# Sparse SwiGLU tiles: second matmuls with the activated values as the stationary side, in one block of four mixing layers on one core

## The chip, the cores and the metric

The kernel runs on one core of a Trainium2 chip. Its time is the device time of one launch in microseconds (us). The profile shows one execution, with the engines TensorE (PE, and PEld for its weight loads), VectorE (DVE), ScalarE (ACT), GpSimd (POOL) and SyncE (SP, which issues DMAs).

## The reference, cut to what matters

The whole computation is four layers, each a spatial mixer followed by a mixture of experts, on 2048 tokens (8 images of 16 x 16 pixels) of 64 channels. The change lies in the last mixture of experts only, a SwiGLU with 8 experts, of which each token uses 2:

```python
def _L3_ffn_ref(x, router_w, w1, w2, w3):       # w1, w3: (8, 682, 64); w2: (8, 64, 682)
    flat = x.reshape(-1, C)                      # 2048 x 64
    probs = softmax(flat @ router_w.T)
    topk_probs, topk_idx = top_k(probs, 2)       # normalised to sum 1, then scattered into gates (2048, 8)
    h1 = einsum('nc,ehc->neh', flat, w1)
    h3 = einsum('nc,ehc->neh', flat, w3)
    h = silu(h1) * h3
    y = einsum('neh,ech->nec', h, w2)
    out = einsum('ne,nec->nc', gates, y)
```

## The kernel before, in words

Only the chosen (token, expert) pairs of this layer are computed. The 4096 pairs are sorted by expert and padded to N_TILES = 39 tiles of 128 pairs, each tile with one expert. The steps for tile i, with the lines of the profile:

- GpSimd gathers the tile's rows from HBM (line 694, tile GZ, three of them, the line's `ROWS` holds the row numbers); SyncE loads the expert's 576 KB of weights (line 579, WT, six slots; a slot is free when `down_ready` says so).
- `turn(i)` on TensorE transposes the rows into bank 6 of PSUM (line 1161), and ScalarE copies them to SBUF (`copy_rows`, line 845, ZG).
- `up(i)`: 11 fp32 matmuls (lines 1172 and 1175) give the hidden values of both branches, 128 hidden units by 128 tokens each; the two branches use the upper and the lower 64 rows of the array. A fp32 matmul shows as two records in the trace.
- ScalarE applies SiLU (lines 862, 864, 865, tile SG), VectorE multiplies the branches (lines 1689, 1691, 1692, tile HH, hidden units on partitions, tokens on columns).
- `down(i)`: six fp32 matmuls over the chunks k of 128 hidden units (line 1194), with 128 x 64 of W2 as the stationary side and HH's 128 tokens streamed. Even chunks add up in partitions 0 to 63 of bank 7, odd ones in 64 to 127: two partial sums, channels on partitions.
- `take_parts(i)` on VectorE copies both sums to SBUF (line 1683, YP, three of them). `fold(i)` on TensorE (line 1203) has YP as the stationary side and streams a constant of 64 columns with two ones per column. That adds the two sums and turns them into rows of tokens, in bank 6.
- `take_rows(i)` on ScalarE copies these rows (line 851, YS, three of them); GpSimd scatters them to HBM (line 702).

After the last tile the rows are loaded again (lines 585 and 872), weighted by the gates on VectorE (line 1703), added up and transposed on TensorE (line 1229), added to X and stored. Idle turns (line 880) are matmuls whose results nobody reads, issued ahead of stages in which TensorE would stand idle.

The order on each engine is the one in which the code is written. TensorE's loop for tile i is: turn(i+1), fold(i-3), up(i), down(i-1). ScalarE's is: copy_rows(i+1), take_rows(i-3), the three SiLUs. GpSimd issues the gather of tile i, which waits for turn(i-3), and then the scatter of tile i-7. Engines wait for each other by counted semaphores, which have the names in the code.

Of the kernel before, what the change touches and what calls it, by code (L numbers as in the profile page):

```python
# [16 lines left out]
ACT = mybir.ActivationFunctionType  # L17
# [4 lines left out]
P = 128  # L22
N_IMG, C, H, W = 8, 64, 16, 16
# [29 lines left out]
SWCH = SWF + 1  # L53
# [6 lines left out]
N_TILES = (2 * N_TOK + E * (TILE - 1)) // TILE  # L60
NGK = 2 * GT
WT_W2 = W1_COLS
WT_COLS = W1_COLS + SWCH * C
WSLOTS = 6
# [18 lines left out]
D_TRI, D_PREFIX, D_ONES, D_START, D_CUM, D_IOTA, D_GROUP, D_ROWNO, D_SPARE, D_FOLD, D_END = (int(C_END) + np.cumsum(  # L83
    [0, P, P + E, P, 16, 2 * E * E, P, 2 * GT, 1, N_TILES, C])).tolist()
# [69 lines left out]
def program(nc, d, out):  # L154
    ctx = ExitStack()
    with ctx:
# [7 lines left out]
        PS = [PSA[:, i * BLK:(i + 1) * BLK] for i in range(8)]  # L164
# [34 lines left out]
        def const2(a, n):  # L199
            return CST2[:, a - int(C_END):a - int(C_END) + n]  # L200
# [73 lines left out]
        TURNS = (10, 11, 3, 7, 6, 9)  # L274
# [51 lines left out]
        WT = [arena(WT_COLS) for _ in range(WSLOTS)]  # L326
# [4 lines left out]
        HH = [arena(6 * P) for _ in range(2)]  # L331
        YP = [arena(P) for _ in range(3)]
# [12 lines left out]
        YS = [sb(f"YS{s}", [P, C]) for s in range(3)]  # L345
# [14 lines left out]
        def bank_c(i):  # L360
# [5 lines left out]
        S = {n: sem(n) for n in """  # L366
            mw_loaded mw_ready kv_clear kv_ready kv_done q_ready q_done scratch_stored vw_loaded
            key_ready sprod_ready psprod_ready sprod_used smx_ready sc_ready att_ready attp_ready asum_ready vprod_ready vprod_used pvprod_ready pvprod_used out2_ready out2_loaded0 out2_loaded1
            wb_loaded bn_ready h2_clear x2_ready x3_ready x2_done x3_done ft_ready dft_ready wa_ready h2_ready inv_ready inv_used inv_added
            zt_ready zt_copied zt_stored oh_ready cnt_ready cntb_ready rank_ready ohi_ready val_ready ohq_ready  # L370
            inv3_ready rows_ready yrows_ready eidx_ready gz_loaded0 gz_loaded1 gz_loaded2 wt_loaded0 wt_loaded1 wt_loaded2 wt_loaded3 wt_loaded4 wt_loaded5 wpack_stored zg_done zg_copied
            upa_ready upb_ready upc_ready upd_ready silu_done h3_ready down_ready yp_ready fold_ready ys_ready ys_stored0 ys_stored1 ys_stored2
            yt_loaded0 yt_loaded1 yt_ready ysum_ready out_ready
            far_in far_ready far_known vimg_loaded gen_step
            gain_ready lnb_ready l1w_loaded exp_all x_loaded const_loaded route_loaded mix_loaded conv_w_loaded setup_done
# [331 lines left out]
        def _(act):  # L707
# [32 lines left out]
            for g in range(8):  # L740
                act.wait_ge(S["conv_ready"], g + 1)
                chunk, b, hf = g // 4, g // 2 % 2, g % 2
# [97 lines left out]

            def copy_rows(i):
                act.wait_ge(S["zg_done"], i + 1)
                if i >= 4:
                    act.wait_ge(S["fold_ready"], i - 3)
                act.activation(ZG[i % 2], PS[6][:, 0:P], ACT.Copy).then_inc(S["zg_copied"], 1)  # L845

            def take_rows(i):
                act.wait_ge(S["fold_ready"], i + 1)
                if i >= 3:
                    act.wait_ge(S[f"ys_stored{i % 3}"], 16 * (i // 3))  # L850
                act.activation(YS[i % 3][:], PS[6][:, P:P + C], ACT.Copy).then_inc(S["ys_ready"], 1)

            copy_rows(0)
            for i in range(N_TILES):
                if i + 1 < N_TILES:
                    copy_rows(i + 1)
                if i >= 3:
                    take_rows(i - 3)
                if i >= 2:
                    act.wait_ge(S["h3_ready"], 3 * (i - 1))  # L860
                act.wait_ge(S["upa_ready"], i + 1)
                act.activation(SG[i % 2][:, 0:4 * P], bank_a(i)[:], ACT.Silu).then_inc(S["silu_done"], 1)  # L862
                act.wait_ge(S["upb_ready"], i + 1)
                act.activation(SG[i % 2][:, 4 * P:5 * P], bank_b(i)[:, 0:P], ACT.Silu).then_inc(S["silu_done"], 1)
                act.activation(SG[i % 2][TAIL, 5 * P:6 * P], bank_b(i)[0:SWT, P:2 * P], ACT.Silu).then_inc(S["silu_done"], 1)
            for i in range(N_TILES - 3, N_TILES):
                take_rows(i)
            for s_ in range(3):
                act.wait_ge(S[f"ys_stored{s_}"], 16 * len(range(s_, N_TILES, 3)))
            for b in range(NB):  # L870
# [6 lines left out]
        def _(pe):  # L877
            def idle_turns(n, bank):
                for _ in range(n):
                    nc.tensor.matmul(PS[bank][:], IDENT, CST[:, 0:BLK], start=True, stop=True, skip_group_check=True)  # L880
# [104 lines left out]
            for g in range(0, 8, 2):  # L985
# [5 lines left out]
                for tap in range(TAPS):  # L991
                    for hf in range(HALVES):
# [3 lines left out]
                        mm = nc.tensor.matmul(PS[(g + hf) % 4][0:CCH, :], half(CW, hf)[:, o:o + CCH], win, start=(tap == 0),  # L996
                                              stop=(tap == TAPS - 1))
# [3 lines left out]
            for n in range(E * HCH):  # L1001
                mm = nc.tensor.matmul(PS[5][:, n:n + 1], L1W[:, n * P:(n + 1) * P], LN1[0:C, n // HCH:n // HCH + 1], start=True, stop=True)
# [4 lines left out]
            for n in range(len(SHIFTS) + 2):  # L1007
                if n < len(SHIFTS):
                    pe.wait_ge(S["prd_ready"], n + 1)
                    for k in range(TAPS):  # L1010
                        mm = nc.tensor.matmul(PS[n % 3][:, 0:HPIX], IDENT, PRD[n % 3][:, k * HPIX:(k + 1) * HPIX], start=(k == 0),  # L1011
                                              stop=(k == TAPS - 1))
                    mm.then_inc(S["amp_ready"], 1)
                if n - 2 in PE_SHIFTS:
                    pe.wait_ge(S["smp_ready"], PE_SHIFTS.index(n - 2) + 1)
                    for b in range(NB):
                        mm = nc.tensor.matmul(PS[6 + b][:], IDENT, blk(PE_SMP[PE_SHIFTS.index(n - 2) % 2], b), start=(n - 2 == PE_SHIFTS[0]),
                                              stop=(n - 2 == PE_SHIFTS[-1]))
# [24 lines left out]
            for j in range(2):  # L1043
                for i in range(2):
                    mm = nc.tensor.matmul(PS[6 + j][:], QW[j][i], zq[:, i], start=(i == 0), stop=(i == 1))
# [109 lines left out]
            def turn(i):  # L1155
                pe.wait_ge(S[f"gz_loaded{i % 3}"], 16 * (i // 3 + 1))
                if i >= 1:
                    pe.wait_ge(S["zg_copied"], i)
                if i >= 5:
                    pe.wait_ge(S["ys_ready"], i - 4)  # L1160
                nc.tensor.matmul(PS[6][:, 0:P], GZ[i % 3][:], IDENT, start=True, stop=True).then_inc(  # L1161
                    S["zg_done"], 1)

# [24 lines left out]
            def down(i):  # L1188
                pe.wait_ge(S["h3_ready"], 3 * (i + 1))
                if i >= 1:  # L1190
                    pe.wait_ge(S["yp_ready"], i)
                for k in range(SWCH):
                    hf = k % 2
                    mm = nc.tensor.matmul(PS[7][hf * C:(hf + 1) * C, 0:P], WT[i % WSLOTS][:, WT_W2 + k * C:WT_W2 + (k + 1) * C],  # L1194
                                          HH[i % 2][:, k * P:(k + 1) * P], start=(k < 2), stop=(k >= SWCH - 2), skip_group_check=True)
                mm.then_inc(S["down_ready"], 1)

            def fold(i):
                pe.wait_ge(S["yp_ready"], i + 1)
                if i >= N_TILES - 4:  # L1200
                    pe.wait_ge(S["zg_copied"], N_TILES)
                    pe.wait_ge(S["ys_ready"], i)
                nc.tensor.matmul(PS[6][:, P:P + C], YP[i % 3], const2(D_FOLD, C), start=True, stop=True).then_inc(
                    S["fold_ready"], 1)

            idle_turns(TURNS[4], 5)
            pe.wait_ge(S["yrows_ready"], 1)
# [1 line left out]
            for i in range(N_TILES):  # L1209
                if i + 1 < N_TILES:  # L1210
                    turn(i + 1)
                if i >= 3:
                    fold(i - 3)
                up(i)
                if i >= 1:
                    down(i - 1)
            fold(N_TILES - 3)
            down(N_TILES - 1)
            for i in range(N_TILES - 2, N_TILES):
                fold(i)  # L1220
            idle_turns(TURNS[5], 7)

            for b in range(NB):
                for k in range(2):
# [9 lines left out]
        def _(dve):  # L1234
# [441 lines left out]
            route(3)  # L1676
            dve.wait_ge(S["h2_clear"], 3)

            def take_parts(i):
                dve.wait_ge(S["down_ready"], i + 1)  # L1680
                if i >= 3:
                    dve.wait_ge(S["fold_ready"], i - 2)
                dve.tensor_copy(YP[i % 3], PS[7][:, 0:P]).then_inc(S["yp_ready"], 1)

            for i in range(N_TILES):
                h, g = HH[i % 2], SG[i % 2]
                dve.wait_ge(S["upc_ready"], i + 1)
                dve.wait_ge(S["silu_done"], 3 * i + 1)
                dve.tensor_tensor(h[:, 0:4 * P], g[:, 0:4 * P], bank_c(i)[:], ALU.mult).then_inc(S["h3_ready"], 1)  # L1689
                dve.wait_ge(S["silu_done"], 3 * i + 3)  # L1690
                dve.tensor_tensor(h[:, 4 * P:5 * P], g[:, 4 * P:5 * P], bank_b(i)[:, 2 * P:3 * P], ALU.mult).then_inc(S["h3_ready"], 1)
                dve.tensor_tensor(h[TAIL, 5 * P:6 * P], g[TAIL, 5 * P:6 * P], bank_b(i)[TAIL, P:2 * P], ALU.mult).then_inc(
                    S["h3_ready"], 1)
                if i >= 1:
                    take_parts(i - 1)
            take_parts(N_TILES - 1)
            ch.settle()
            for b in range(NB):
                gs = slice(b * GT // NB, (b + 1) * GT // NB)
# [109 lines left out]
```

## Time and profile before

| | us |
|---|---|
| median of 3 runs | 764.53 |
| lowest and highest of them | 763.32, 765.0 |
| the profiled execution's own time | 763.04 |
| its span in the trace | 761.2 |
| TensorE busy | 663.0 (87%) |
| VectorE busy | 425.1 (56%) |
| ScalarE busy | 279.8 (37%) |
| GpSimd busy | 267.0 (35%) |

The 39 tiles take the stretch from about 625 to 744 us of the span. The busy time of TensorE is modelled: records overlap, so the length of a record (0.27 us for most here) is not what it costs; the distance from one record's start to the next one's is.

### The profile page before, as it was taken

Reading aid. Unit: us, or ns where it says so; the run is one execution under the profiler, and the core shown is the slowest. Engines: PE = TensorE matmul, PEld = TensorE weight load, DVE = VectorE, ACT = ScalarE, POOL = GpSimd, SP = SyncE. Lnnn points to the kernel's source line nnn. Section 1 sums busy time; section 2 is a strip of 40 time slices with the busy share of each in tenths; the row PEclk is TensorE's granted clock in tenths of the full one; section 3 lists DMA queues with packets and bytes.
Section 4 is the critical chain, followed back from the end, with each engine's and each line's share of the span. In section 5 each row is a group of like instructions: output and inputs, shape, how many; then the busy total and the mean of one; then the engine's idle time right before and its main releaser. Section 6 shows DMA issues by size and latency. Waiting matters only on the chain.

```text
span 761.2 us, 11501 instructions
## 1 busy us (share of the span) xinstructions
PE 663.0 (87%) x4121; PEld 363.1 (48%) x4121; DVE 425.1 (56%) x709; ACT 279.8 (37%) x516; POOL 267.0 (35%) x204
## 2 busy tenths in 40 slices
PE   8973999889998889976579998999649688999996
PEld 4442888443334423333334434233313447888884
DVE  3025999343336443459989955333639464545452
ACT  1125500035661356546540004566270224454540
POOL 5000565210002310249939943000105225666641
PEclk9985999999999999999999999999969899999999
DMA  7465400104330054112000010523000338777734
GB/s 229 111 137 123 162 1 1 55 2 121 98 83 8 22 124 111 53 53 76 21 1 0 1 55 1 139 79 101 0 1 0 87 90 302 243 232 241 232 106 88
DMA packets 45396, 68.28 MB, mean 90 GB/s; under 512 B 12432, under 2 KB 33552, under 8 KB 45216
## 3 DMA queue, kind: packets, MB, share of 16 engines
q1 hardware_dynamic: 38688, 62.14, 28.6%
q0 software_dynamic: 2496, 3.84, 1.5%
q10 hardware_dynamic: 4160, 1.62, 0.9%
q8 instruction: 31, 0.51, 0.3%
q14 instruction: 21, 0.17, 0.1%
HBM read 58.79 MB, written 13.51 MB: 95 GB/s over the span
## 4 chain that ended last, share of the span: by engine, by line
PE 52%; DVE 24%; DMA 7%; issue 6%; POOL 6%; ACT 3%; SPq 1%; ACTq 1%; DVEq 0%; POOLq 0%
PE psall L932 11%; PE psall L938 10%; PE psall L1172 7%; DVE ARENA L1581 5%; DVE ARENA L1613 4%; PE psall L996 4%; PE psall L1194 4%; POOL RSTD L610 3%; POOL ARENA L669 2%; PE psall L1161 2%; DVE ARENA L1478 2%; PE psall L1011 2%; PE psall L1127 2%; PE psall L894 1%; DMA HWTT<-gate_scratch 1%
## 5 line engine op out<-in xcount | busy, mean ns | idle before, releaser
L610 POOL TENSOR_TENSOR RSTD<-VEPS,NEGHALF 128x8 f32<-128x8 f32 x16 | 26.0, 1644 | 210.5 <-DVE VEPS L1248 201.9
L718 ACT ACTIVATE GELT<-psall,B 128x512 f32<-128x512 f32 x96 | 58.4, 687 | 66.2 <-PE psall L932 66.2
L711 ACT ACTIVATE SQ<-psall 128x512 f32<-128x512 f32 x16 | 9.6, 597 | 183.4 <-PE psall L894 183.4
L932 PE MATMUL psall<-Z,EW 64*128 64x512 f32 x256 | 67.0, 642 | 0.6 <-ACT GELT L718 0.4
L1172 PE MATMUL psall<-ARENA 64*128 64x128 f32 x468 | 62.4, 280 | 2.0 <-DMA ARENA<-w_rows 1.2
L1689 DVE TENSOR_TENSOR ARENA<-ARENA,psall 128x512 f32<-128x512 f32 x39 | 26.8, 688 | 60.9 <-ACT ARENA L862 60.9
L880 PE MATMUL psall<-CST 128*128 128x512 f32 x124 | 59.9, 630 | 0.0
L1172 PEld LDWEIGHTS psall<-ARENA 64*128 64x128 f32 x468 | 55.0, 187 | 4.9 <-ACT ARENA L845 2.3
L669 POOL TENSOR_TENSOR ARENA<-ARENA 128x1024 f32<-128x1024 f32 x21 | 50.5, 2404 | 17.7 <-DVE ARENA L1613 16.4
L694 POOL DMA_INDIRECT GZ<-z_rows,ROWS x39 | 37.8, 970 | 52.9 <-PE psall L1161 28.2
L1613 DVE TENSOR_TENSOR ARENA<-ARENA,psall 128x1024 f32<-128x1024 f32 x48 | 54.4, 1208 | 3.2 <-ACT psall L796 3.2
L1382 DVE SCALAR_TENSOR_TENSOR HWTT<-psall,B,HWTT 128x512 f32<-128x512 f32 x24 | 18.0, 751 | 64.5 <-PE psall L938 41.7
L1175 PE MATMUL psall<-ARENA 64*128 64x128 f32 x390 | 53.8, 282 | 0.0
L1011 PE MATMUL psall<-ARENA,CST 128*128 128x128 f32 x306 | 39.2, 289 | 13.8 <-DVE ARENA L1478 13.7
L938 PE MATMUL psall<-GELT,EW 128*64 128x512 f32 x192 | 46.5, 604 | 4.7 <-DVE HWTT L1382 4.7
L1085 PE MATMUL psall<-ARENA,CST 128*128 128x512 f32 x108 | 49.1, 598 | 1.2 <-DVE ARENA L1613 1.1
L1581 DVE SCALAR_TENSOR_TENSOR ARENA<-ARENA,RPK,psall 128x512 f32<-128x512 f32 x65 | 43.6, 777 | 7.3 <-ACT ARENA L775 6.2
L1175 PEld LDWEIGHTS psall<-ARENA 64*128 64x128 f32 x390 | 46.3, 187 | 0.0
L702 POOL DMA_INDIRECT y_rows<-YS,YROWS x39 | 38.4, 986 | 19.7 <-issue 10.1
L1011 PEld LDWEIGHTS psall<-ARENA,CST 128*128 128x128 f32 x306 | 37.8, 204 | 14.6 <-DVE ARENA L1478 14.6
L663 POOL TENSOR_TENSOR ARENA<-XC,ARENA 128x512 f32<-128x512 f32 x33 | 41.0, 1278 | 10.3 <-ACT XC L787 8.9
L932 PEld LDWEIGHTS psall<-Z,EW 64*128 64x128 f32 x256 | 22.9, 194 | 42.6 <-issue 18.3
(252 smaller groups left out, 1224.0 us busy)
## 6 DMA issues: line engine op xcount, KB each, us to landing
ARENA<-w_rows SPq DMA_DIRECT2D x39, 576.0 KB
HWTT<-gate_scratch SPq DMA_DIRECT2D x24, 256.0 KB, 3.9
XC<-gate_scratch SPq DMA_DIRECT2D x24, 256.0 KB, 4.1
EW<-in_experts SPq DMA_DIRECT2D x24, 128.5 KB, 3.6
w_rows<-in_swiglu SPq DMA_DIRECT2D x2, 1536.0 KB
z_rows<-ARENA SPq DMA_DIRECT2D x4, 512.0 KB, 5.4
ARENA<-v_scratch SPq DMA_DIRECT2D x32, 55.0 KB
conv_scratch<-ARENA SPq DMA_DIRECT2D x32, 54.0 KB
```

What stands on the lines that cost most here:

```text
L610: pool.tensor_tensor(RSTD[:, gs], VEPS[:, gs], NEGHALF[:, gs], ALU.pow).then_inc(S["ln_rstd"], 1)
L669: pool.tensor_tensor(OACC, OACC, POOL_RING[at % RING], ALU.add).then_inc(S["pvprod_used"], 1)
L718: act.activation(GEL[u % 8], PS[u % 4][:], ACT.Gelu, bias=B1[:, bass.ds(i * 8 + (m * 16 + (u // 8) * 2 + chunk), 1)]).then_inc(S["gelu_don ...
L880: nc.tensor.matmul(PS[bank][:], IDENT, CST[:, 0:BLK], start=True, stop=True, skip_group_check=True)
L932: nc.tensor.matmul(PS[2 * chunk + hf][:], half(w1, hf)[:, chunk * P:(chunk + 1) * P], half(blk(Z, b), hf), start=True, stop=True).then_inc ...
L938: mm = nc.tensor.matmul(PS[4 + b][hf * C:(hf + 1) * C, :], EW[slot][:, EW_W2 + chunk * C:EW_W2 + (chunk + 1) * C], GEL[4 * b + 2 * chunk + ...
L1011: mm = nc.tensor.matmul(PS[n % 3][:, 0:HPIX], IDENT, PRD[n % 3][:, k * HPIX:(k + 1) * HPIX], start=(k == 0), stop=(k == TAPS - 1))
L1085: mm = nc.tensor.matmul(PS[6 + h][:], IDENT, PE_RING[at % RING][:, h * BLK:(h + 1) * BLK], start=(at == 0), stop=(at == len(PE_POS) - 1), ...
L1172: return nc.tensor.matmul(bank[:, col:col + P], w[0:C, chunk * P:(chunk + 1) * P], z[0:C], start=True, stop=True)
L1175: return nc.tensor.matmul(bank[:, col:col + P], w[C:P, chunk * P:(chunk + 1) * P], z[C:P], start=True, stop=True)
L1581: dve.scalar_tensor_tensor(score_products(t), keys, RPK[:, kk:kk + 1], PS[6 + t % 2][:].rearrange("p (a x) -> p a x", x=W // 2), ALU.add, ...
L1613: dve.tensor_tensor(dst.rearrange("p (c y x) -> p c y x", c=16, y=4), vw[:, :, ky:ky + 4, kx:kx + W], w_, ALU.mult).then_inc(S[ready], 1)
```

## The change

The six matmuls of a tile's second layer are turned round: HH, 128 hidden units by 128 tokens, is the stationary side, and the 64 columns of W2 are streamed. The result of all six adds up in one sum, tokens on partitions and channels on columns. So the partial sums, VectorE's copy of them and the folding matmul are gone: 39 copies and 39 matmuls. ScalarE copies the rows from bank 7 directly, and does so after the SiLUs of the next tile (tile i-1 in the loop for tile i) instead of before those of the third (tile i-3). Bank 7 is now free when ScalarE has copied it, so down(i) waits for `ys_ready`; bank 6 belongs to turn alone, and the waits between fold and turn are gone. The nine idle turns after the stage write to bank 5 instead of bank 7. The array YP and the folding constant stay allocated and loaded.

```diff
@@ ScalarE
             def copy_rows(i):
                 act.wait_ge(S["zg_done"], i + 1)
-                if i >= 4:
-                    act.wait_ge(S["fold_ready"], i - 3)
                 act.activation(ZG[i % 2], PS[6][:, 0:P], ACT.Copy).then_inc(S["zg_copied"], 1)
 
             def take_rows(i):
-                act.wait_ge(S["fold_ready"], i + 1)
+                act.wait_ge(S["down_ready"], i + 1)
                 if i >= 3:
                     act.wait_ge(S[f"ys_stored{i % 3}"], 16 * (i // 3))
-                act.activation(YS[i % 3][:], PS[6][:, P:P + C], ACT.Copy).then_inc(S["ys_ready"], 1)
+                act.activation(YS[i % 3][:], PS[7][:, 0:C], ACT.Copy).then_inc(S["ys_ready"], 1)
...
                 if i + 1 < N_TILES:
                     copy_rows(i + 1)
-                if i >= 3:
-                    take_rows(i - 3)
...
-            for i in range(N_TILES - 3, N_TILES):
-                take_rows(i)
+                if i >= 1:
+                    take_rows(i - 1)
+            take_rows(N_TILES - 1)
@@ TensorE
                 if i >= 1:
                     pe.wait_ge(S["zg_copied"], i)
-                if i >= 5:
-                    pe.wait_ge(S["ys_ready"], i - 4)
                 nc.tensor.matmul(PS[6][:, 0:P], GZ[i % 3][:], IDENT, start=True, stop=True).then_inc(
                     S["zg_done"], 1)
...
             def down(i):
                 pe.wait_ge(S["h3_ready"], 3 * (i + 1))
                 if i >= 1:
-                    pe.wait_ge(S["yp_ready"], i)
+                    pe.wait_ge(S["ys_ready"], i)
                 for k in range(SWCH):
-                    hf = k % 2
-                    mm = nc.tensor.matmul(PS[7][hf * C:(hf + 1) * C, 0:P], WT[i % WSLOTS][:, WT_W2 + k * C:WT_W2 + (k + 1) * C],
-                                          HH[i % 2][:, k * P:(k + 1) * P], start=(k < 2), stop=(k >= SWCH - 2), skip_group_check=True)
+                    mm = nc.tensor.matmul(PS[7][:, 0:C], HH[i % 2][:, k * P:(k + 1) * P],
+                                          WT[i % WSLOTS][:, WT_W2 + k * C:WT_W2 + (k + 1) * C], start=(k == 0), stop=(k == SWCH - 1),
+                                          skip_group_check=True)
                 mm.then_inc(S["down_ready"], 1)
-
-            def fold(i):
-                pe.wait_ge(S["yp_ready"], i + 1)
-                if i >= N_TILES - 4:
-                    pe.wait_ge(S["zg_copied"], N_TILES)
-                    pe.wait_ge(S["ys_ready"], i)
-                nc.tensor.matmul(PS[6][:, P:P + C], YP[i % 3], const2(D_FOLD, C), start=True, stop=True).then_inc(
-                    S["fold_ready"], 1)
...
-                if i >= 3:
-                    fold(i - 3)
                 up(i)
                 if i >= 1:
                     down(i - 1)
-            fold(N_TILES - 3)
             down(N_TILES - 1)
-            for i in range(N_TILES - 2, N_TILES):
-                fold(i)
-            idle_turns(TURNS[5], 7)
+            idle_turns(TURNS[5], 5)
@@ VectorE
-            def take_parts(i):
-                dve.wait_ge(S["down_ready"], i + 1)
-                if i >= 3:
-                    dve.wait_ge(S["fold_ready"], i - 2)
-                dve.tensor_copy(YP[i % 3], PS[7][:, 0:P]).then_inc(S["yp_ready"], 1)
...
-                if i >= 1:
-                    take_parts(i - 1)
-            take_parts(N_TILES - 1)
```

On TensorE, in the middle of the 39 tiles, the end of an up, a down, and the beginning of the next up stand before in this order (the shapes are those of the result; psall is PSUM, ARENA holds WT, HH, ZG and YP, CST the constants):

```order
L1172 MATMUL psall<-ARENA 128x128 [waits upd_ready]
L1175 MATMUL psall<-ARENA 128x128
L1172 MATMUL psall<-ARENA 128x128
L1194 MATMUL psall<-ARENA 64x128 [waits yp_ready,h3_ready]
L1194 MATMUL psall<-ARENA 64x128 x5
L1161 MATMUL psall<-CST,GZ 128x128 [waits ys_ready,zg_copied,gz_loaded2]
L1203 MATMUL psall<-CST,ARENA 128x64 [waits yp_ready]
L1172 MATMUL psall<-ARENA 128x128 [waits h3_ready,wt_loaded1,zg_copied]
```

The same place now (line 1188 is down, 1156 turn, 1167 and 1170 up):

```order
L1167 MATMUL psall<-ARENA 128x128 [waits upd_ready]
L1170 MATMUL psall<-ARENA 128x128
L1167 MATMUL psall<-ARENA 128x128
L1188 MATMUL psall<-ARENA 128x64 [waits ys_ready,h3_ready]
L1188 MATMUL psall<-ARENA 128x64 x5
L1156 MATMUL psall<-CST,GZ 128x128 [waits zg_copied,gz_loaded1]
L1167 MATMUL psall<-ARENA 128x128 [waits h3_ready,wt_loaded0,zg_copied]
```

The fold between turn and up is gone, the results of down are 128 x 64, and down waits for ScalarE's copy (`ys_ready`) in place of VectorE's (`yp_ready`). On ScalarE, the loop of one tile before:

```order
L845 ACTIVATE ARENA<-psall 128x128 [waits fold_ready,zg_done]
L851 ACTIVATE YS<-psall 128x64 [waits ys_stored2,fold_ready]
L862 ACTIVATE ARENA<-psall 128x512 [waits upa_ready,h3_ready]
L864 ACTIVATE ARENA<-psall 128x128 [waits upb_ready]
L865 ACTIVATE ARENA<-psall 42x128
```

and now (843 is the copy of gathered rows, 849 that of the tile's results, 858 to 861 SiLU):

```order
L843 ACTIVATE ARENA<-psall 128x128 [waits zg_done]
L858 ACTIVATE ARENA<-psall 128x512 [waits upa_ready,h3_ready]
L860 ACTIVATE ARENA<-psall 128x128 [waits upb_ready]
L861 ACTIVATE ARENA<-psall 42x128
L849 ACTIVATE YS<-psall 128x64 [waits ys_stored0,down_ready]
```

The copy of the results moved behind the SiLUs and waits for down itself. The orders of SyncE and GpSimd are unchanged.

## Rows read from the trace of the kernel before

**Rows 1.** The page, chain that ended last: share of the span by engine.
```profile
PE 52%; DVE 24%; DMA 7%; issue 6%; POOL 6%; ACT 3%; SPq 1%; ACTq 1%; DVEq 0%; POOLq 0%
```

**Rows 2.** Busy time by stretch: start:end, length, PE, PEld, DVE, ACT, POOL, clock, DMA.
```profile
637.50:734.00 96.50, 96.50 (x1257) 84.63 (x1256) 48.45 (x132) 47.08 (x166) 63.19 (x65) 1.00 0.72 232
```

**Rows 3.** Instructions in order of time, one tile: start us, length us, engine, line.
```profile
634.51 0.88 PE L1194 MATMUL psall<-ARENA 128*64 128x128 f32 x12
...
640.36 0.63 PEld L1194 LDWEIGHTS psall<-ARENA 128*64 128x64 f32 x12
640.36 0.88 PE L1194 MATMUL psall<-ARENA 128*64 128x128 f32 x12
...
641.16 0.30 PEld L1161 LDWEIGHTS psall<-CST,GZ 128*128 128x128 f32 x2 [0.17 <-issue]
641.38 0.30 PEld L1203 LDWEIGHTS psall<-CST,ARENA 128*128 128x128 f32 x2
641.75 0.18 PEld L1172 LDWEIGHTS psall<-ARENA 64*128 64x128 f32 x1
...
643.20 1.00 POOL L702 DMA_INDIRECT y_rows<-YS,YROWS  x1 [0.30 <-issue]
643.28 0.63 PEld L1194 LDWEIGHTS psall<-ARENA 128*64 128x64 f32 x12
```

**Rows 4.** Groups by line, 560 to 761: busy us, mean ns of one | idle before.
```profile
L1194 PE MATMUL psall<-ARENA 128*64 128x128 f32 x468 | 34.2, 281 | 0.9 <-DVE ARENA L1683 0.9
L1689 DVE TENSOR_TENSOR ARENA<-ARENA,psall 128x512 f32<-128x512 f32 x39 | 26.8, 688 | 60.9 <-ACT ARENA L862 60.9
L1683 DVE COPY ARENA<-psall 128x128 f32<-128x128 f32 x39 | 11.4, 292 | 2.2 <-PE psall L1194 1.1
L1151 PEld LDWEIGHTS psall<-VAL,OHQ 128*128 128x128 bf16 x32 | 1.4, 98 | 1.8 <-DVE OHQ L1305 1.2 <-issue 0.6
L1137 PE MATMUL psall<-CST,Z 128*128 128x128 f32 x8 | 1.1, 277 | 0.0
```

**Rows 5.** Instructions in order of time: other records with 128x128 stationary, ahead of the tiles.
```profile
598.71 1.93 PE L914 MATMUL psall<-ROUTER,Z 128*128 128x16 f32 x16 [0.44 <-DVE Z L1267]
600.49 1.07 PE L1137 MATMUL psall<-CST,Z 128*128 128x128 f32 x8
...
618.14 0.34 PEld L1151 LDWEIGHTS psall<-VAL,OHQ 128*128 128x128 bf16 x8 [0.80 <-DVE OHQ L1305]
```

**Rows 6.** Instructions in order of time: weight loads of the first tiles.
```profile
625.88 0.19 PEld L1161 LDWEIGHTS psall<-CST,GZ 128*128 128x128 f32 x1
626.19 0.18 PEld L1172 LDWEIGHTS psall<-ARENA 64*128 64x128 f32 x1
...
631.74 0.30 PEld L1161 LDWEIGHTS psall<-CST,GZ 128*128 128x128 f32 x2 [0.17 <-issue]
632.98 0.18 PEld L1172 LDWEIGHTS psall<-ARENA 64*128 64x128 f32 x1 [0.94 <-ACT ARENA L845]
```

**Rows 7.** Instructions in order of time: weight loads around the last up.
```profile
736.91 0.64 PEld L1194 LDWEIGHTS psall<-ARENA 128*64 128x64 f32 x12
737.72 0.30 PEld L1203 LDWEIGHTS psall<-CST,ARENA 128*128 128x128 f32 x2 [0.17 <-issue]
738.08 0.18 PEld L1172 LDWEIGHTS psall<-ARENA 64*128 64x128 f32 x1
```

**Rows 8.** The chain in order of time, at both ends of the stage.
```profile
620.64 4.10 DMA GZ<-z_rows,ROWS
...
740.95 0.29 DVE ARENA L1692
...
741.57 0.14 issue
...
743.22 0.27 issue
...
744.76 2.17 DMA y_rows<-YS,YROWS
```

## What I expect of it, and why

> **What bounds the kernel now.** I read the page's chain that ended last first: TensorE carries 52% of it [rows 1], VectorE 24%. The changed work lies in one stage only, the 39 sparse tiles, so the shares of the whole span say little. The table by stretches is the next view: from 637.5 to 734.0 us TensorE is busy 96.50 of 96.50 us at a granted clock of 1.00 (2.4 GHz), with VectorE at 48.45, ScalarE at 47.08, GpSimd at 63.19 us [rows 2]. So TensorE alone sets the pace there, and what its instructions cost is what a tile costs. The downs of tiles 1 and 36 start at 634.51 and 736.91 [rows 3, 7]: 35 tiles in 102.40 us, 2.93 us each.
>
> One tile is read from the weight loads in order of time [rows 3], start to start:
> - down (line 1194, 12 records: six fp32 matmuls of two passes each) 640.36 to 641.16: 0.80
> - turn and fold together 641.16 to 641.75: 0.59
> - up (lines 1172 and 1175) 641.75 to 643.28: 1.53
>
> The sum is 2.92; there is no gap. Inside down the records follow at (0.88 - 0.28) / 11 = 0.055 us [rows 3, 4] (0.88 is the time of all 12, 0.28 the length of one); 12 of them are 0.66, and the 0.14 left is the stretch before turn's first load, where the loader stands idle 0.17 us.
>
> **The second matmuls, turned round.** Before, a record loads 64 columns of W2 and streams 128 tokens, and even and odd chunks use different halves of the array. After, a record loads 128 columns of HH and streams 64. How fast such records follow each other is the whole question. The trace has fp32 records with 128x128 loaded on both sides of 64 streamed columns: 16 of them with 16 columns (line 914) go from 598.71 to the next group's start at 600.49, 1.78 / 16 = 0.111; 8 with 128 columns (line 1137) take (1.07 - 0.28) / 7 = 0.113 [rows 4, 5]. Eight times the columns cost nothing, so it is the load of 128 fp32 columns that sets the spacing at 16, and 64 lies between these rows. I take 0.111: 12 x 0.111 = 1.33 us, against 0.80. **Plus 0.53 per tile.** Down and turn then have the same shape, so I add no stretch between them.
>
> The Trainium skill, TensorEngine Tiling (Array Packing), section Performance Considerations, speaks against this change: where the streamed side has at most 64 columns, it says to swap the sides and tile by columns, which is what the kernel before does, for up to a factor of 2. By that rule 12 x 0.055 would become 0.055 x 2 x 12 = 1.32, an estimate; the rows above give the same sum without it.
>
> **The fold and its copies.** With fold gone, turn goes straight to up. Turn's second load at 625.88 is followed by up's first at 626.19 [rows 6]; turn's two loads are 0.30 - 0.19 = 0.11 apart [rows 3, 6], so turn costs 0.11 + 0.31 = 0.42 in place of 0.59. **Minus 0.17 per tile.** The bounds: load to load, turn to fold, is 0.22 [rows 3], which would be the most it can give back. The 39 copies on VectorE (292 ns each) come to 11.4 us [rows 4], and are worth nothing: VectorE idles 60.9 us for ScalarE's SiLU in this stage [rows 4], and up of the next tile covers them.
>
> **Net per tile** +0.53 - 0.17 = +0.36: 1.53 + 1.33 + 0.42 = 3.28 us. Times 35: **+12.6**.
>
> **The edges.** Down of tile 0 is new time too, but up of tile 2 started only at 632.98, after the loader had idled 0.94 [rows 6]; the row names ScalarE's copy, which tile 2 doesn't need, so I take it for the weights' DMA. Turn 3 then moves from 631.74 to 632.27, and 0.42 later is 632.69: hidden, 0 (0.53 if the wait isn't the DMA's). Down of tile 36 to up of tile 38 takes 738.08 - 736.91 = 1.17 now with a fold alone [rows 7]. After, the last load is at 11 x 0.111 = 1.22, and from the last load of 64-column records to up it is 738.08 - 737.72 - 0.11 = 0.25: 1.47, **+0.3**.
>
> The tail, from up of tile 38 (738.08) to the last row scatter's start (744.76), is 6.68 us [rows 7, 8]: two folds, two VectorE copies and two ScalarE copies in a chain. After: up 1.53, down 37 until 2.86, its result at most 0.28 later (one record's length [rows 4]), ScalarE 0.27 with its start (estimate from the 0.29 of VectorE's copy, twice as wide), then 0.14 to TensorE [rows 8], so down 38 starts at 3.55; tile 38's products are ready before, at 740.95 + 0.29 = 741.24 [rows 8], that is 3.16. 3.55 + 1.33 + 0.28, + 0.27 for ScalarE, + 0.27 to GpSimd [rows 8] = 5.70. **Minus 1.0.** Bounds 0 and -2. Everything behind (scatter, loads, transposes) is as it was; the nine idle turns start with the stage's end, as now.
>
> **New waits.** Down of tile i now waits for ScalarE's copy of tile i-1's rows, in the one bank 7. That copy stands behind SiLU of tile i, and can start when down of i-1 ends; down of i comes turn and up later, 1.95 us, for one copy shorter than the 0.29 of the VectorE copy it replaces: nothing. On ScalarE the copy also waits until the scatter of tile i-3 has landed, and next tile's copy of gathered rows and SiLU queue behind it. GpSimd starts that scatter some 2.04 us after a turn (641.16 to 643.20) [rows 3]. The copy that needs it comes two tiles after that turn, at 6.56 us: 4.5 us for landing. The last scatter took 2.17, and the first gather 4.10 [rows 8]. So nothing, with little to spare at the worst. Before, the copies of gathered rows waited for fold (both in bank 6); that goes, off the path.
>
> **Sum:** 12.6 + 0.3 - 1.0 = +11.9 us. The profiled execution took 763.04 us around a span of 761.2, which would become 774.9; the median of the runs before is 764.53, so 776.4.
>
> **Rivals.**
> 1. *Faster: loads hidden.* If TensorE loaded HH behind the streaming of the record before at the spacing of the streamed columns, half of 0.111, down would be 12 x 0.055 = 0.66, without a stretch before turn: 1.53 + 0.66 + 0.42 = 2.61, -0.31 x 36 = -11.2, and a tail of -2.0: -13.2, 751.3. For it: bf16 records with 128x128 loaded follow at (0.34 - 0.10) / 7 = 0.035 [rows 4, 5], so loads of 128 columns can be fast. Against: that is bf16; all fp32 rows say 0.11. It decides below 0.081 a record, where 12 records make up just for the fold. Chance 0.05.
> 2. *No change.* At about 0.081 a record the stage stays at 2.93 a tile, and the tail's -1.0 gives 763.5. No row of fp32 lies there; it is between rows at 0.035 and 0.111. Chance 0.03. The Trainium skill, TensorE: Matmul & The Clock Gate, section Back-to-back issue gap, has a sustained spacing of about 81 ns for load and matmul pairs at 128 columns, which would be this case; the fp32 rows here do not agree with it, at 111.
> 3. *Slower still: loads in series.* If a load of HH could not overlap the streaming, a record would be 0.111 + 0.055 = 0.166: 2.0 for down, +0.67 a tile more, 24 us: 800. Against it: 128 columns streamed cost no more than 16 [rows 5]. Chance 0.04.
> 4. *The new wait bites.* From a landing of about 6.0 us the scatter would hold ScalarE's copy so long that down waits (two tiles of 3.28, plus 1.95, less 2.04 and about half a microsecond for copy and signals). At 7 us a tile would be some 3.8: +18 more, 794. The slowest row I read is 4.1. Chance 0.04.
>
> **How the numbers follow.** The forecast has 0.84: 776.4. Its ends: 0.110 to 0.113 a record is -0.4 to +0.9 (36 x 12 x 0.001 and 0.002); fold worth 0.22 is -1.8; the tail -1.0 to +1.0; tile 0 +0.5. That is +8.7 to +14.3, on runs between 763.3 and 765.0: 772.0 to 779.3; I widen to 771.5 and 779.7 for what a change of the array's tiling between up and down might do. Rivals 1, 3 and 4 lie outside, with 2: 0.16. About 0.2% (1.5 us) is the least that measuring this kernel can tell from nothing. Faster: rival 1 and a third of rival 2, 0.06; same: the rest of rival 2, 0.02; slower: the forecast and rivals 3 and 4, 0.92.
>
> **What would show it.** Right: down takes 1.33 us from its first load to turn's, the loader has no idle stretch before turn, turn to up 0.42, tiles start 3.28 us apart, TensorE has no idle time from tile 3 to 38, and the last scatter starts 5.7 us after up of tile 38. Wrong: records of down spaced by under 0.08 (rival 1 or 2) or 0.16 (rival 3); TensorE idle with the release put down to the rows' copy (rival 4); or fold's 0.17 not given back.

## The result, and the profile after

| | before | after |
|---|---|---|
| median of 4 runs, us | 764.4 | 774.52 |
| lowest and highest, us | 763.32, 765.0 | 774.31, 775.38 |
| ratio, with its 95% interval | | 1.0137 [1.0121, 1.0153] |
| the profiled execution's own time, us | 763.04 | 774.62 |
| its span, us | 761.2 | 772.8 |

The changed kernel is slower by 10.1 us by the medians, 11.6 us by the two profiled executions. Measured again beside other kernels, it took 775.93 against 764.0 us, 1.0149 [1.0122, 1.0177].

The page of the changed kernel, chain that ended last, answers to [rows 1]; of the costliest groups, the one line of the new second matmuls follows.

```profile
PE 54%; DVE 23%; DMA 7%; issue 6%; POOL 5%; ACT 3%; SPq 1%; ACTq 1%; DVEq 0%; POOLq 0%
...
L1188 PE MATMUL psall<-ARENA 128*128 128x64 f32 x468 | 60.5, 279 | 0.4 <-ACT YS L849 0.4
```

TensorE's share rose from 52 to 54%. The last figures of the second line say that TensorE waited for ScalarE's copy 0.4 us in all: the new wait costs next to nothing.

Busy time by stretch of the changed kernel (columns as in [rows 2]):

```profile
637.50:733.00 95.50, 95.50 (x1046) 88.52 (x1045) 34.12 (x87) 44.61 (x146) 56.75 (x59) 1.00 0.64 212
```

TensorE is busy all the time, as before, at the same clock; VectorE has lost its copies (34.12 of 95.50 us, against 48.45 of 96.50; part of that is that the stretch now holds 29 tiles in place of 33), and the experiment without fold below shows how little came of it.

Instructions of the changed kernel in order of time, weight loads and matmuls of one tile, to be laid beside [rows 3]:

```profile
700.00 1.42 PEld L1188 LDWEIGHTS psall<-ARENA 128*128 128x128 f32 x12
700.00 1.55 PE L1188 MATMUL psall<-ARENA 128*128 128x64 f32 x12
...
701.34 0.30 PEld L1156 LDWEIGHTS psall<-CST,GZ 128*128 128x128 f32 x2
...
701.76 0.18 PEld L1167 LDWEIGHTS psall<-ARENA 64*128 64x128 f32 x1
...
703.29 0.86 PEld L1188 LDWEIGHTS psall<-ARENA 128*128 128x128 f32 x7
```

Start to start: down 1.34 us (0.80 before), turn to up 0.42 (0.59 with fold), up 1.53 as before: 3.29 us a tile. The loader is busy through all 12 loads (1.42 us), and turn's first load shows no idle time ahead of it; it had 0.17 before.

The first tiles, weight loads in order of time ([rows 6] before):

```profile
630.91 1.41 PEld L1188 LDWEIGHTS psall<-ARENA 128*128 128x128 f32 x12
632.25 0.30 PEld L1156 LDWEIGHTS psall<-CST,GZ 128*128 128x128 f32 x2
632.67 0.18 PEld L1167 LDWEIGHTS psall<-ARENA 64*128 64x128 f32 x1
...
634.20 1.41 PEld L1188 LDWEIGHTS psall<-ARENA 128*128 128x128 f32 x12
```

And the last, all engines ([rows 7, 8] before):

```profile
749.35 1.41 PEld L1188 LDWEIGHTS psall<-ARENA 128*128 128x128 f32 x12
...
750.84 0.37 PE L1167 MATMUL psall<-ARENA 64*128 64x128 f32 x1
...
753.96 0.22 ACT L849 ACTIVATE YS<-psall 128x64 f32<-128x64 f32 x1 [0.81 <-PE psall L1188]
754.29 1.41 PEld L1188 LDWEIGHTS psall<-ARENA 128*128 128x128 f32 x12 [0.51 <-DVE ARENA L1668]
...
756.38 0.97 POOL L702 DMA_INDIRECT y_rows<-YS,YROWS  x1 [0.96 <-ACT YS L849]
```

From down of tile 1 to down of tile 36 are 749.35 - 634.20 = 115.15 us, against 102.40: +12.75. From there to up of tile 38 1.49, against 1.17. From that up to the last scatter 756.38 - 750.84 = 5.54, against 6.68. Down of tile 1 began 0.31 earlier than before (634.20, 634.51). 12.75 + 0.32 - 1.14 - 0.31 = 11.62 us, which is the difference of the spans, 11.6.

### The profile page after: what moved, and what is told of

It is laid out like the page before. It is cut to its first block, busy times and chain, and to the rows that moved or that the text cites. A ratio compares the mean times of both kernels' runs of the same rounds, so it can differ in the third digit from the quotient of the medians.

```text
span 772.8 us, 11231 instructions
## 1 busy us (share of the span) xinstructions
PE 677.5 (88%) x4043; PEld 383.1 (50%) x4043; DVE 413.6 (54%) x670; ACT 283.7 (37%) x516; POOL 267.2 (35%) x204
## 4 chain that ended last, share of the span: by engine, by line
PE 54%; DVE 23%; DMA 7%; issue 6%; POOL 5%; ACT 3%; SPq 1%; ACTq 1%; DVEq 0%; POOLq 0%
PE psall L929 11%; PE psall L935 10%; PE psall L1188 7%; PE psall L1167 7%; DVE ARENA L1563 5%; PE psall L993 4%; DVE ARENA L1595 4%; POOL RSTD L610 3%; POOL ARENA L669 2%; DVE ARENA L1460 2%; PE psall L1008 2%; PE psall L1124 1%; PE psall L891 1%; PE psall L1156 1%; ACT ARENA L807 1%
## 5 line engine op out<-in xcount | busy, mean ns | idle before, releaser
L1188 PE MATMUL psall<-ARENA 128*128 128x64 f32 x468 | 60.5, 279 | 0.4 <-ACT YS L849 0.4
L1188 PEld LDWEIGHTS psall<-ARENA 128*128 128x128 f32 x468 | 55.2, 191 | 5.1 <-DVE ARENA L1668 0.5
L1008 PEld LDWEIGHTS psall<-ARENA,CST 128*128 128x128 f32 x306 | 37.9, 205 | 14.3 <-DVE ARENA L1460 14.3
```

Source lines behind the costliest of these rows:

```text
L1188: mm = nc.tensor.matmul(PS[7][:, 0:C], HH[i % 2][:, k * P:(k + 1) * P], WT[i % WSLOTS][:, WT_W2 + k * C:WT_W2 + (k + 1) * C], start=(k == ...
```

## The experiments

Theory L says that loading 128 fp32 columns sets the spacing of the new second matmuls. The edits are to the changed kernel. These runs spread more than the first ones: the kernel before took 761.24 to 768.65 us beside them. So a tile's length in the trace is the sharper measure, and each time is compared with the kernel before on the same chip.

**One part alone: the old second matmuls without fold.** This prices the two parts of the change apart.

```diff
-                    mm = nc.tensor.matmul(PS[7][:, 0:C], HH[i % 2][:, k * P:(k + 1) * P],
-                                          WT[...][:, WT_W2 + k * C:WT_W2 + (k + 1) * C], start=(k == 0), ...
+                    hf = k % 2
+                    mm = nc.tensor.matmul(PS[7][hf * C:(hf + 1) * C, 0:P], WT[...][:, WT_W2 + k * C:WT_W2 + (k + 1) * C],
+                                          HH[i % 2][:, k * P:(k + 1) * P], start=(k < 2), ...
```

> The changed kernel with the second matmuls of the kernel before (64 columns of W2 loaded, 128 tokens streamed, two partial sums) but no fold and no copies of the parts: the rows that are stored are the first 64 columns of the unfolded sums, so adding the parts and turning them into rows is left out. It prices the two halves of the change apart. Both theories: down back at 0.80 us, turn and up as in the changed kernel: a tile of 1.53 + 0.80 + 0.42 = 2.75, and 764.4 - 0.17 x 36 - 2 for the shorter tail = 756. If fold cost nothing on the path, 764.

Measured: 757.0 us, 0.9921 [0.9885, 0.9957] of the kernel before, 1 us above the forecast. Its weight loads in order of time:

```profile
699.98 0.63 PEld L1189 LDWEIGHTS psall<-ARENA 128*64 128x64 f32 x12
700.78 0.30 PEld L1156 LDWEIGHTS psall<-CST,GZ 128*128 128x128 f32 x2 [0.17 <-issue]
...
702.73 0.64 PEld L1189 LDWEIGHTS psall<-ARENA 128*64 128x64 f32 x12
```

Down is back at 0.80, a tile takes 2.75 us. So dropping fold and its copies is worth 2.93 - 2.75 = 0.18 us a tile, and turning the matmuls round costs 3.29 - 2.75 = 0.54. Over the tiles the change joins a gain of about 7 us with a loss of about 20 (estimates: 39 x 0.18 and 37 x 0.54).

**Streaming less.** If the load sets the pace, streaming fewer columns must change nothing.

```diff
-                    mm = nc.tensor.matmul(PS[7][:, 0:C], ..., WT[...][:, WT_W2 + k * C:WT_W2 + (k + 1) * C], ...
+                    mm = nc.tensor.matmul(PS[7][:, 0:8], ..., WT[...][:, WT_W2 + k * C:WT_W2 + k * C + 8], ...
```

> The changed kernel streaming only 8 of the 64 columns of W2 in each second matmul (the other 56 output channels of the sparse layer are left out). Theory L, the load of 128 fp32 columns sets the spacing: down stays at 1.34 us, and the time within 1 us of 774.5 (the last record's switch may give 0.02 a tile). Rival, streaming is not hidden behind the load: 56 columns less are 0.047 us a record, 0.56 a tile, and 754.

Measured: 780.44 us, 1.0202 [1.0153, 1.025] of the kernel before. Weight loads in order of time, and after them the stretches at the end of the stage (columns as in [rows 2]):

```profile
690.38 1.42 PEld L1188 LDWEIGHTS psall<-ARENA 128*128 128x128 f32 x12
691.71 0.30 PEld L1156 LDWEIGHTS psall<-CST,GZ 128*128 128x128 f32 x2
693.67 1.42 PEld L1188 LDWEIGHTS psall<-ARENA 128*128 128x128 f32 x12
```

```profile
745.00:755.00 10.00, 10.00 (x118) 9.38 (x118) 3.53 (x9) 4.49 (x15) 3.34 (x5) 1.00 0.08 27
755.00:762.00 7.00, 6.59 (x41) 6.03 (x38) 1.18 (x3) 1.48 (x5) 2.04 (x3) 0.59 0.03 9
```

Down is 1.33 and a tile 3.29 us with an eighth of the columns streamed. The tile speaks for L, as expected. The time missed the 1 us around 774.5: it came out longer. Of the 6.8 us between the spans of the two profiled executions (779.6 and 772.8), 3.2 lie ahead of the first tile, in stages that the edit leaves alone (its turn starts at 628.08, against 624.85), 2.2 from there to the last scatter, and 1.4 behind it. For the 2.2 the second view shows a reason: in the last tiles the granted clock was 0.59, where the changed kernel's was 1.00 (from 743 to 758 us); it was also 0.66 from 629 to 634. So it was repeated with 32 columns.

> The changed kernel streaming 32 of the 64 columns of W2 in each second matmul (the other 32 output channels of the sparse layer are left out). With 8 columns a tile kept its 3.29 us, yet the end of the stage ran at a granted clock of 0.59 from 755 to 762 us. Theory L, the load of 128 fp32 columns sets the spacing: 3.29 us a tile, and the whole time that of the changed kernel, 774.5 to 776, if the clock stays at 1.00 through the last tiles. Rival, streaming counts: 32 columns less are 0.027 us a record, 0.32 a tile, 12 us less.

Measured: 777.29 us, 1.017 [1.0146, 1.0194]. The same two views:

```profile
692.79 1.42 PEld L1188 LDWEIGHTS psall<-ARENA 128*128 128x128 f32 x12
694.12 0.30 PEld L1156 LDWEIGHTS psall<-CST,GZ 128*128 128x128 f32 x2
696.08 1.08 PEld L1188 LDWEIGHTS psall<-ARENA 128*128 128x128 f32 x9
```

```profile
755.00:762.00 7.00, 6.59 (x34) 4.57 (x34) 1.18 (x3) 1.20 (x5) 1.97 (x3) 1.00 0.05 14
```

A tile is 3.29 us with half the columns too, and the clock stayed at 1.00 there. The time lies 1.3 us above the forecast range, and again ahead of the tiles: the first turn starts at 627.13, 2.3 later than in the changed kernel, and from there to the last scatter it takes 131.83 us, against 131.53. With 128 fp32 columns loaded, what is streamed, from 8 to 64 columns, doesn't count.

**Loading less.** 64 of the 128 tokens, into one half of the array.

```diff
-                    mm = nc.tensor.matmul(PS[7][:, 0:C], HH[i % 2][:, k * P:(k + 1) * P], ...
+                    mm = nc.tensor.matmul(PS[7][0:C, 0:C], HH[i % 2][:, k * P:k * P + C], ...
```

> The changed kernel with only tokens 0 to 63 of HH loaded in each second matmul, into one half of the array (the results of tokens 64 to 127 of each tile are left out). Theory L: a record costs the load of its columns, 64 at 0.055 us: 12 x 0.055 = 0.66, plus at most 0.14 for the switch of tiling, as long as the split kernel with 24 records in pairs, so the pairs are truly side by side: a tile of 2.6 to 2.8, 750 to 757. Rival, six results added up in one place cannot follow each other faster than 0.11: no change from the changed kernel.

Measured: 757.64 us, 0.9903 [0.9871, 0.9936]; 0.6 above the forecast range.

```profile
690.38 0.77 PEld L1188 LDWEIGHTS psall<-ARENA 128*64 128x64 f32 x12
...
691.22 0.30 PEld L1156 LDWEIGHTS psall<-CST,GZ 128*128 128x128 f32 x2
...
693.17 0.77 PEld L1188 LDWEIGHTS psall<-ARENA 128*64 128x64 f32 x12
```

Half the columns loaded: down 0.84 in place of 1.34 us, a tile 2.79. Adding up six results in one place is not what holds the records apart.

**Loading the same in two halves.** All 128 tokens, 64 at a time, into the two column halves of the array in turn: twice the records, the same columns loaded in all.

```diff
-                    mm = nc.tensor.matmul(PS[7][:, 0:C], HH[i % 2][:, k * P:(k + 1) * P],
+                    for hf in range(HALVES):
+                        mm = nc.tensor.matmul(PS[7][hf * C:(hf + 1) * C, 0:C], HH[i % 2][:, k * P + hf * C:k * P + (hf + 1) * C],
```

> The changed kernel, with each of its six second matmuls split in two: 64 tokens of HH are loaded at a time, the 64 columns of W2 are streamed, and the two halves go to the two column halves of the array (24 records of 64 columns loaded, 64 streamed). Theory L, the loader takes one load after the other at 0.055 us per 64 fp32 columns: 24 x 0.055 = 1.33 us for down, plus some 0.14 for the switch of the array's tiling, so 0 to 5 us slower than the changed kernel's 774.5: 775 to 780. Rival H, the two halves load and stream side by side, so that a pair costs what one costs: 12 x 0.055 = 0.66 plus 0.14, a tile of 2.75 in place of 3.29 us, and 774.5 - 0.54 x 37 = 754.5, faster than the kernel before.

Measured: 757.96 us, 0.991 [0.9883, 0.9937].

```profile
700.54 0.78 PEld L1189 LDWEIGHTS psall<-ARENA 128*64 128x64 f32 x24
701.39 0.30 PEld L1156 LDWEIGHTS psall<-CST,GZ 128*128 128x128 f32 x2
703.34 0.19 PEld L1189 LDWEIGHTS psall<-ARENA 128*64 128x64 f32 x3
```

24 records take 0.85 us, as long as the 12 of the experiment before: the second half is free. L held in that a load sets the pace, and fell in that loads follow one another: into two halves of the array they run side by side. A tile is 2.80 us, and the variant, which computes all that the kernel computes, beats both kernels. The Trainium skill, TensorEngine Tiling (Array Packing), section Key Properties, says that different tiles can load and multiply in parallel; these rows agree, 24 loads in the time of 12.

The kernel before already works that way, which the prediction's main account did not use. Here are its matmuls of one tile that had begun by 640.46, by 640.60 and by 640.70 us:

```profile
640.36 0.33 PE L1194 MATMUL psall<-ARENA 128*64 128x128 f32 x2
640.36 0.44 PE L1194 MATMUL psall<-ARENA 128*64 128x128 f32 x4
640.36 0.55 PE L1194 MATMUL psall<-ARENA 128*64 128x128 f32 x6
```

They come in pairs, one record for each half, and a pair every 0.11 us. So the 0.055 us a record of the prediction is a mean over two halves: in one half a record that loads 64 columns and streams 128 takes 0.11 us, about as long as one that loads 128 and streams 64. The swap by itself costs next to nothing per record. What makes down 1.34 us in place of 0.80 is that the records no longer run two at a time.

Once more, beside the changed kernel on one chip:

> The changed kernel once more, to be compared with the three that follow on the same chip. From the two traces: 1.2 to 1.7% over the kernel before.

> The variant in two halves of 64 tokens once more, beside the changed kernel on one chip. From its trace (down 0.85 us, a tile of 2.80): 0.49 x 37 = 18 us below the changed kernel, and 0.7 to 1.1% below the kernel before.

Measured: the changed kernel 775.93 us, 1.0149 [1.0122, 1.0177]; the variant in halves 759.83 us, 0.9937 [0.991, 0.9964]. 16 us apart, 0.6% below the kernel before: the gain is there, a little less than expected.

**The second matmuls in bf16.** HH is written in bf16, and W2 is read as the upper halves of its fp32 words, so each matmul is one record in place of two.

```diff
-        HH = [arena(6 * P) for _ in range(2)]
+        HH = [arena(3 * P).bitcast(BF16) for _ in range(2)]
...
+                    w2 = WT[i % WSLOTS][:, WT_W2 + k * C:WT_W2 + (k + 1) * C].bitcast(BF16)[:, 1:2 * C:2]
```

> The changed kernel with HH written in bf16 and W2 read as bf16 (the upper halves of its fp32 words), so the second matmuls are one record each, with a lower precision of that step. Theory L, the price is that of loading fp32 weights: 6 records at 0.035 to 0.055 us, 0.21 to 0.33, a tile of 1.53 + 0.3 + 0.42 = 2.25, and 774.5 - 1.0 x 37 = 736 to 741. Rival, the spacing of 0.111 belongs to the shape and not to fp32 loads: 6 x 0.111 = 0.67, and 750.

Measured: 752.04 us, 0.9841 [0.9798, 0.9885]. Instructions in order of time, and the waits from 637 to 720 us (who waited for whom: total us, times, longest):

```profile
700.41 0.23 PEld L1189 LDWEIGHTS psall<-ARENA 128*128 128x128 bf16 x6
...
700.58 0.30 PEld L1156 LDWEIGHTS psall<-CST,GZ 128*128 128x128 f32 x2
...
703.01 0.22 ACT L849 ACTIVATE YS<-psall 128x64 f32<-128x64 f32 x1 [1.76 <-DMA y_rows<-YS,YROWS]
...
703.38 0.19 PE L1189 MATMUL psall<-ARENA 128*128 128x64 bf16 x1 [0.77 <-ACT YS L849]
```

```profile
ACT YS L849 <- DMA y_rows<-YS,YROWS: 34.2, 26, 3.1
...
PE psall L1189 <- ACT YS L849: 14.6, 14, 2.2
```

Down takes 0.17 us, 0.028 a record: the spacing of 0.111 belongs to fp32 loads, not to the shape. The Trainium skill, TensorE: Matmul & The Clock Gate, section Weight-path perf modes, has a faster weight load for 128 columns of a type other than fp32; the rows agree (0.028 against 0.111 us). But the time missed the 736 to 741 expected by 11 us: now the scatter holds ScalarE's copy, and the copy holds down, 14.6 us in 83. That is rival 4 of the prediction, in a kernel whose tiles are short. More buffers should take it away:

```diff
-        YS = [sb(f"YS{s}", [P, C]) for s in range(3)]
+        YS = [sb(f"YS{s}", [P, C]) for s in range(6)]
```

> The bf16 variant of the second matmuls with six buffers for the rows to be scattered in place of three. In the bf16 run TensorE waited 14.6 us for ScalarE's copy of rows, and that copy 34.2 us for scatters to land. Theory, the new wait for the scatter's landing bites as soon as a tile is short: with six buffers it goes, and GpSimd's two issues per tile are the next bound (0.97 + 0.97 + 2 x 0.30 = 2.54 us a tile), so some 5 us below the bf16 run with three. Rival, the scatters are limited by their own queue: no change.

Measured: 745.58 us, 0.977 [0.9724, 0.9816], 6.5 us below the bf16 variant with three (on another chip). Instructions in order of time:

```profile
690.38 0.97 POOL L694 DMA_INDIRECT GZ<-z_rows,ROWS  x1 [0.30 <-issue]
...
691.65 0.99 POOL L702 DMA_INDIRECT y_rows<-YS,YROWS  x1 [0.31 <-issue]
692.10 0.23 PEld L1189 LDWEIGHTS psall<-ARENA 128*128 128x128 bf16 x6
...
692.95 0.97 POOL L694 DMA_INDIRECT GZ<-z_rows,ROWS  x1 [0.30 <-issue]
...
694.68 0.23 PEld L1189 LDWEIGHTS psall<-ARENA 128*128 128x128 bf16 x6
```

No wait for a scatter is left; a tile takes 694.68 - 692.10 = 2.58 us, and that is GpSimd's pace, two issues and two pauses from 690.38 to 692.95. TensorE now waits for gathers, 11.0 us of the 83 from 637 to 720 in its weight loads, so still faster second matmuls alone should not shorten the tile; no run tried it.

In the variant in halves ScalarE's copy also waits for scatters, 14.3 us in all from 637 to 736, yet TensorE is never idle. The same six buffers there:

> The variant in two halves of 64 tokens, with six buffers for the rows to be scattered in place of three. In the traces of that variant ScalarE's copy waits some 14 us in all for scatters to land, but TensorE shows no wait for the copy. Theory, that wait is covered: within 2 us of the variant with three buffers, 757 to 760, and a tile of 2.80. Rival, it holds TensorE in some tiles: 3 us or more less.

Measured: 758.32 us, 0.9915 [0.9887, 0.9943]; a tile 2.80. The wait is covered, as expected.

## Why the prediction came out right, point by point

- *Spacing of the new records.* Forecast 0.111 us, so 1.33 for down, from rows with 16 and 128 streamed columns; measured 1.34. Shown to be the fp32 load by streaming 8 and 32 columns (3.29 a tile, unchanged), loading 64 (2.79), and bf16 (0.028 a record). Two readings behind it were not sound. The row with 128 streamed columns (line 1137) is a group of transposes, one record each, whose loads last 0.14 us against 0.19 for matmuls with the same shape (line 914), so it was no like case; turn's two loads, 128 columns each with 128 streamed, are 0.11 apart and bear the figure out. And the 0.055 of before is half the distance from pair to pair: +0.53 is right, but it comes from the second half of the array no longer working alongside, which the second estimate (0.055 x 2 x 12 = 1.32) has and the main account has not.
- *Fold.* Forecast -0.17 a tile; 0.17 in the trace (0.59 to 0.42), 0.18 with the old matmuls and no fold. VectorE's 11.4 us of copies gave nothing on the path.
- *A tile, and 35 of them.* Forecast 3.28 and +12.6; measured 3.29 and +12.75.
- *The edges.* Down 36 to up 38: 1.47 forecast, 1.49 measured. The tail: -1.0 forecast, -1.14 measured. The stretch behind the last scatter kept its length (16.44 and 16.42 us).
- *The first tiles.* This step missed by 0.31. I took the wait of up of tile 2 until 632.98 for a fixed landing of weights, which would hide down of tile 0 and change nothing else. That it was the landing is borne out: in the trace the last of the 16 signals of that load comes at 632.92, 0.06 ahead of the up. But the landing is not fixed. After, the last signal comes at 632.07, and up started behind turn at 632.67 without a wait. Counted from the first turn, which starts at 624.85 in both, that is 8.07 us before and 7.22 after; in the second trace of the changed kernel it is 7.78, without fold 7.76. So down of tile 0 was hidden, and the 0.31 is spread of a landing from one execution to the next, no working of the change.
- *The base.* 776.4 stood 1.9 above the median measured, 774.52. The steps are not the cause: they give +11.9 against +11.6 between the profiled executions. I added them to a median 1.5 us above the profiled execution of before, while the changed kernel's profiled execution lay at its median. In the second measurement the difference of the medians was 11.9. That the sum lies within 0.3 is in part luck: the tiles missed by +0.15 and the two edges by +0.02 and -0.14, and the landing took away another 0.31.
- *Rivals.* 1 and 2 (loads hidden, or a spacing of 0.081) and 3 (in series) are ruled out for this kernel by 1.34 us for 12 records. Rival 1's price, a tile of 2.61, lies near what the variant in two halves reached by other means (2.80). Rival 4 did not bite here (0.4 us in all); it did in the bf16 variant, and six buffers took it away.

## What to carry to other kernels

Before swapping the sides of a small matmul, price both: with many fp32 columns loaded and few streamed, the weight load is the cost, and its spacing can be read from a group of like matmuls in the trace of before. Look also whether the records as they stand run in pairs in two halves of the array, since a swap to the whole array gives that up; here that is what made the second matmuls slower. If the swap is wanted for the shape of its result, as here, load it in two column halves of the array: here the loads then ran side by side, and a tile took 2.80 us in place of 3.29. A saving on an engine that isn't the bound (39 copies, 11.4 us) was worth nothing here, and in the bf16 variant a shorter tile made a wait bite that was covered before.

## What the runs showed of the hardware that I had not expected

- Two loads of 64 fp32 columns into the two column halves of the array cost together what one costs: 24 records in 0.85 us, 12 into one half in 0.84, 12 of 128 columns in 1.34.
- The granted clock fell while TensorE's loader was busy most of the time. With 8 columns streamed per load it was 0.59 on average between 755 and 762 us, so for the most part at the lower of its two levels (1.2 GHz), and in the 10 us before, at 1.00, the loader had been busy 9.38. With 32 columns it was 1.00 in the same stretch. That the few columns are the reason is not shown: the variant in halves, which streams 64, was at 0.57 from 627 to 635 us in one trace, with the loader busy 6.69 of these 8.00 us, and at 1.00 in its first tiles (625 to 633) in the other.
